# A soft-MoE transformer block on one core: the routing softmax of the first four experts handled ahead of the rest

## The chip, the cores and the metric

The kernel runs on one core of one Trainium2 chip. The metric is the device time of one execution in microseconds (us), the median of several runs. The engines are TensorE (PE in the profile, PEld for its weight loads), VectorE (DVE), ScalarE (ACT), GpSimd (POOL) and SyncE (SP), which issues the DMAs. Each works through its own list of instructions in order, and they wait for one another on semaphores.

## The reference

Everything is float32. 512 tokens (8 images of 64 patches) of width 192 pass through a patch projection, one attention layer with softmax within each image, and a soft mixture of 32 experts with 32 slots each:

```
h = tok(x);  h = h + attn(layernorm(h))
xn = l2norm(layernorm(h));  logits = xn @ (scale * l2norm(phi))       # 512 x (32 experts x 32 slots)
d_w = softmax(logits, over the 32 slots of an expert)
c_w = softmax(logits, over all 1024 slots)
slots = sum over the tokens of an image of d_w * xn   # per image
hid = gelu(slots @ w1 + b1);  eo = hid @ w2 + b2
out = h + c_w @ eo
```

## The kernel before, in words

The 512 tokens lie in NT = 4 tiles of 128 partitions (two images each). The 32 experts are worked in NG = 8 groups of EG = 4; GC = 128 is the number of logit columns of one group, so a tile has 1,024 logit columns, 128 of which belong to the first group ("near", in the change's words) and 896 to the others ("far").

The head runs once: patch projection (`tok`), LayerNorm (`stats1`, `pow1`, `norm1`), transposes (`t1`, `x1T`), keys, values, scores, softmax (`score_max`, `exps`, `prob_sums`), attention output and `residual` (which also takes the statistics for the second norm), `pow2`, `norm2`, the transposed tokens as a rounded high part and a low rest (`t2`, `xnT`, `xnT_lo`), phi normalised and transposed (`phi_squares`, `phi_sums`, `phi_pow`, `phi_factor`, `phi_scale`, `phi_T`, `phi_hi`, `phi_lo`), and the `logits`: ten matmuls of 512 columns per tile, five for each of two PSUM banks. VectorE then takes the maximum of each expert and subtracts it, all 1,024 columns of a tile in one instruction each (`less_max`, lines 661 and 662; for tile 3 in parts, `less_max_rest`), ScalarE takes exponentials (`logits`), VectorE sums those of the first group (`sums`), POOL multiplies (`first_dwn`), and TensorE forms the slots of the first group (`slots_first`, line 965), which ScalarE and VectorE split into high and low parts (`slots_hi_first`, `slots_lo_first`). The first FFN matmul (line 991) waits for those.

In the head the order of each engine's list is written out by hand. `turns` sorts all steps of an engine by a number given for each tile, so `(norm2, (26.2, 33.3, 38.3, 44.3,))` puts norm2 of tile 0 behind every step of VectorE with a smaller number. The numbers are only an order, not times that the hardware keeps.

Then each group runs in two halves of two experts (`body`, u = 0 and 1): `f1_pair` (lines 991 and 1007, w1 in high and low parts), Gelu on ScalarE (line 416), `h_split` on VectorE (lines 580 and 583), `f2` (lines 1046 and 1047), low halves copied by ScalarE (`eol`, line 521) and added by VectorE (`eot`, line 777), and a small DMA that gathers `eot` into `eog`. `combine(j)` (line 1060, 16 matmul passes) adds a group's outputs, weighted with `cwT`, into the PSUM tensor Y; it runs inside the next group, in the first half, between `f1_pair` and `f2`. The last group's combine runs at the end, its last expert apart, since it waits for the last DMA.

In group 0, POOL also forms the weights of group 1 (`dwn`, line 297), does the low part of w2 of expert 1 (line 310), and adds up the remaining exponentials by halving (`sums_rest`, line 323, out `tree` and `sE`). VectorE's `gates` (lines 745 to 751) wait for all of that; VectorE has `h_split` of expert 3 queued behind them. The low parts of the other first weights are `w1_first` (line 305) and `w2_first` (line 310), one POOL instruction of 1,152 columns each.

At the end VectorE adds Y to h (line 809, two tiles each time) and two DMAs write the output.

Of the kernel before, what the change touches and what calls it, by code (L numbers as in the profile page):

```python
# [31 lines left out]
WARM_UP = 10  # L32
SB = S // 2
# [13 lines left out]
def vit_block(nc, xT, wtokT, tokbias, wattnA, wattnC, phi, scale, b2, wts, out):  # L47
# [3 lines left out]
    with ctx:  # L51
# [75 lines left out]
        phCs = hl[:, 0, 0:4, :].rearrange("p t r -> p (t r)")  # L127
        prob = cws
# [30 lines left out]
        rest_up, rE1_up, rest_sum, tree_up = (sem(n) for n in ("rest_up", "rE1_up", "rest_sum", "tree_up"))  # L159
# [33 lines left out]

        def slot_bank(q, first=False):

            bank = (R[:, G, :], R[:, 2, :], Y[:, 0, :], Y[:, 1, :])[q] if first else R[:, SLOT_BANKS[q], :]
            return bank.rearrange("p (b n) -> p n b", b=4)
# [17 lines left out]
        def logit_banks(t):  # L215

            return (Y[:, :, :], R[:, 0:2, :], Y[:, :, :], EO[:, :, :])[t]
# [9 lines left out]
        def _(sp):  # L227
# [16 lines left out]
            def body(j, first, last):  # L244
                for i in range(EG):
                    e = j * EG + i
                    for r in range(2):


                        sp.wait_ge(eo_add, e * 2 + (r + 1))  # L250
                        if i == 0 and r == 0:
                            wait(sp, comb, j)
                        at = S * i + SB * r
                        sp.dma_start(eog[at:at + SB, :, :], eot[:, 2 * (i % 2) + r, :]).then_inc(eo_in[i], 16)
# [9 lines left out]
            for t in range(2):  # L264
                sp.wait_ge(fin_up, t + 1)
                sp.dma_start(out_v[:, 2 * t:2 * t + 2, :], xn[:, 2 * t:2 * t + 2, :]).then_inc(out_done, 16)
            sp.wait_ge(out_done, 32)

        @block.gpsimd
        def _(pool):  # L270
# [31 lines left out]
            def w1_first(e):  # L302

                pool.wait_ge(w1_hi, e + 1)
                nc.gpsimd.tensor_tensor(w1l[:, e, :], raw[:, e, 0:W1], w1h[:, e, :].bitcast(F32),
                                        ALU.subtract).then_inc(w1_lo, 1)

            def w2_first(e):
                pool.wait_ge(w2_hi, e + 1)
                nc.gpsimd.tensor_tensor(w2s[:, e, :, D:2 * D], raw[:, e, W1:W1 + W2].rearrange("p (t d) -> p t d", t=HT),  # L310
                                        w2s[:, e, :, 0:D].bitcast(F32), ALU.subtract).then_inc(w2_lo, 1)
# [19 lines left out]
            def first_dwn(t):  # L331
# [4 lines left out]
            turns((w1_first, (34.2, 37.5,)), (w2_first, (19.7,)), (pow1, (11.0, 13.4, 16.1, 22.4,)),  # L336
                  (phi_pow, (17.5,)), (pow2, (25.5, 31.8, 36.9, 41.5,)), (first_dwn, (40.2, 48.1, 49.0, 50.6,)))
# [26 lines left out]
        def _(act):  # L364
# [118 lines left out]
            def logits(t):  # L483

                act.wait_ge(lgm_up, t + 1)
                near = slice(0, GC if t == NT - 1 else E * S)
                nc.scalar.activation(pe_exp[:, t, near], pe_exp[:, t, near], ACT.Exp).then_inc(lge_up, 1)

            def logits_rest(_):
                act.wait_ge(rest_up, 1)  # L490
                nc.scalar.activation(pe_exp[:, NT - 1, GC:], pe_exp[:, NT - 1, GC:], ACT.Exp).then_inc(lge_up, 1)
# [5 lines left out]
            def gelu_table(_):  # L497
                nc.scalar.preload_act_table(ACT.Gelu)

            turns((fold_vo, (7.7,)), (phi_squares, (12.3, 14.9,)), (phi_scale, (19.6, 23.1,)),  # L500
                  (phi_hi, (26.0, 30.6,)), (x1T, (14.4, 17.3, 24.4, 29.0,)), (keys, (17.9, 22.3, 27.2, 32.1,)),
                  (values, (17.0, 21.0, 28.4, 32.6,)), (exps, (21.3, 25.0, 29.6, 35.6,)),
                  (pT, (22.8, 28.7, 31.8, 37.0,)), (xnT, (28.0, 36.6, 39.9, 45.5,)),
                  (spread, (27.7, 34.1, 40.3, 45.9,)), (logits, (38.5, 44.4, 47.3, 49.6,)),
# [654 lines left out]
```

## Time and profile before

| | us |
|---|---|
| median of 3 runs | 324.54 (324.01 to 324.83) |
| the profiled execution | 327.29 |
| its span, first to last instruction | 325.5 |

| engine | busy us | share |
|---|---|---|
| TensorE | 305.4 | 94% |
| VectorE | 249.6 | 77% |
| ScalarE | 224.1 | 69% |
| POOL | 64.0 | 20% |

The profiled execution is one run, 1.8 us longer than its span. "L583" is line 583 of the kernel. In a timeline a line holds one or several like instructions: start, duration, engine and line, operation, output and inputs, their number, and in brackets how long the engine stood idle before and who released it.

### The profile page before, as it was taken

Reading aid. Unit: us, or ns where it says so; the run is one execution under the profiler, and the core shown is the slowest. Engines: PE = TensorE matmul, PEld = TensorE weight load, DVE = VectorE, ACT = ScalarE, POOL = GpSimd, SP = SyncE. Lnnn points to the kernel's source line nnn. Section 1 sums busy time; section 2 is a strip of 40 time slices with the busy share of each in tenths; the row PEclk is TensorE's granted clock in tenths of the full one; section 3 lists DMA queues with packets and bytes.
Section 4 is the critical chain, followed back from the end, with each engine's and each line's share of the span. In section 5 each row is a group of like instructions: output and inputs, shape, how many; then the busy total and the mean of one; then the engine's idle time right before and its main releaser. Section 6 shows DMA issues by size and latency. Waiting matters only on the chain.

```text
span 325.5 us, 7591 instructions
## 1 busy us (share of the span) xinstructions
PE 305.4 (94%) x2604; PEld 284.5 (87%) x2604; DVE 249.6 (77%) x422; ACT 224.1 (69%) x485; POOL 64.0 (20%) x106
## 2 busy tenths in 40 slices
PE   8878886889989999999999999999999999999994
PEld 8777664788979999999999999999999999999992
DVE  1365978798996879777977898698969896978651
ACT  1268744693966778768785969596869686968630
POOL 1160531399650201020102010201020111000000
PEclk9997977999999999999999999999999999999996
DMA  6990000003746283737455554646373728281111
GB/s 205 402 409 20 1 2 0 0 2 106 235 123 220 67 272 96 249 116 223 156 183 161 179 187 152 193 146 206 133 218 132 231 110 241 98 289 54 36 38 60
DMA packets 20414, 48.41 MB, mean 149 GB/s; under 512 B 2381, under 2 KB 11245, under 8 KB 20398
## 3 DMA queue, kind: packets, MB, share of 16 engines
q1 hardware_dynamic: 20398, 48.21, 45.7%
q8 instruction: 9, 0.15, 0.2%
q14 instruction: 7, 0.06, 0.1%
HBM read 41.51 MB, written 0.39 MB: 129 GB/s over the span
## 4 chain that ended last, share of the span: by engine, by line
PE 83%; DVE 9%; DMA 3%; issue 2%; ACT 1%; POOL 1%; SPq 0%; DVEq 0%; ACTq 0%; POOLq 0%
PE R L1046 23%; PE R L991 22%; PE R L1007 11%; PE R L1047 10%; PE R L949 4%; PE Y L1060 4%; DMA pe_exp<-xT_dram 2%; DVE hl L583 2%; PE R L844 1%; DVE pe_exp L662 1%; DVE mE L661 1%; PE R L1078 1%; DVE hh L580 1%; DMA eog<-eot 1%; DVE phs L722 1%
## 5 line engine op out<-in xcount | busy, mean ns | idle before, releaser
L1046 PE MATMUL R<-w2s,hh 128*128 128x384 f32 x384 | 113.8, 364 | 3.2 <-issue 1.6
L1047 PE MATMUL R<-w2s,hl 128*128 128x192 f32 x384 | 96.2, 250 | 0.0
L416 ACT ACTIVATE hf<-R,raw 128x256 f32<-128x256 f32 x192 | 74.2, 507 | 27.7 <-PE R L1007 27.7
L1046 PEld LDWEIGHTS R<-w2s,hh 128*128 128x128 f32 x384 | 72.1, 188 | 7.2 <-issue 3.9
L1047 PEld LDWEIGHTS R<-w2s,hl 128*128 128x128 f32 x384 | 73.3, 191 | 0.0
L583 DVE TENSOR_TENSOR hl<-hf,hh 128x512 fp32r<-128x512 f32 x96 | 66.3, 718 | 2.6
L991 PE MATMUL R<-xABh,w1h 128*128 128x256 f32 x192 | 56.4, 294 | 1.5 <-DVE xABl L607 1.5
L991 PE MATMUL R<-xABl,w1h 128*128 128x256 f32 x192 | 54.2, 282 | 0.0
L991 PE MATMUL R<-xABh,w1l 128*128 128x256 f32 x192 | 54.1, 282 | 0.0
L570 DVE TENSOR_TENSOR w2s<-raw,w2s 128x1152 fp32r<-128x1152 f32 x30 | 42.1, 1404 | 10.1 <-ACT w2s L403 9.8
L580 DVE CAST hh<-hf 128x512 fp32r<-128x512 f32 x64 | 29.1, 455 | 24.8 <-ACT hf L416 24.8
L521 ACT ACTIVATE eol<-R 128x192 f32<-128x192 f32 x64 | 22.8, 356 | 32.4 <-PE R L1047 28.3
L565 DVE TENSOR_TENSOR w1l<-raw,w1h 128x1152 fp32r<-128x1152 f32 x30 | 41.1, 1371 | 1.3 <-ACT w1h L398 1.3
L991 PEld LDWEIGHTS R<-xABh,w1h 128*128 128x128 f32 x192 | 36.4, 190 | 4.1 <-issue 1.9
L398 ACT ACTIVATE w1h<-raw 128x1152 fp32r<-128x1152 f32 x32 | 39.2, 1226 | 0.0
L403 ACT ACTIVATE w2s<-raw 128x1152 fp32r<-128x1152 f32 x32 | 37.3, 1167 | 0.0
L991 PEld LDWEIGHTS R<-xABl,w1h 128*128 128x128 f32 x192 | 36.6, 190 | 0.0
L991 PEld LDWEIGHTS R<-xABh,w1l 128*128 128x128 f32 x192 | 36.6, 190 | 0.0
L297 POOL TENSOR_TENSOR cws<-pe_exp,gexp 128x128 f32 (+1 forms) x32 | 17.4, 572 | 89.1 <-PE R L1078 85.4
L297 POOL TENSOR_TENSOR dwn<-pe_exp,rE 128x128 f32 (+1 forms) x32 | 12.5, 415 | 85.8 <-PE R L949 69.2
L1007 PE MATMUL R<-xCh,w1h 64*128 64x256 f32 x192 | 28.8, 296 | 0.0
L1007 PE MATMUL R<-xCl,w1h 64*128 64x256 f32 x192 | 27.1, 279 | 0.0
(183 smaller groups left out, 454.5 us busy)
## 6 DMA issues: line engine op xcount, KB each, us to landing
raw<-wts_dram SPq DMA_DIRECT2D x32, 579.0 KB, 5.6
raw<-wts_dram SPq DMA_DIRECT2D x32, 576.0 KB, 4.0
eog<-eot SPq DMA_DIRECT2D x64, 96.0 KB, 3.0
pe_exp<-xT_dram SPq DMA_DIRECT2D x4, 384.0 KB, 7.8
phT<-phi_dram SPq DMA_DIRECT2D x1, 768.0 KB, 8.6
eog<-wtokT_dram SPq DMA_DIRECT2D x1, 576.0 KB, 6.3
wat<-wattnA_dram SPq DMA_DIRECT2D x1, 385.5 KB
out_dram<-xn SPq DMA_DIRECT2D x2, 192.0 KB, 2.0
```

The lines of the kernel that those rows point to most:

```text
L297: return nc.gpsimd.tensor_tensor(dst[:, t, :].rearrange("p (e s) -> p e s", s=S), pe_exp[:, t, bass.ds(j * GC, GC)].rearrange("p (e s) -> ...
L398: nc.scalar.activation(w1h[:, par, :], raw[:, slot, 0:W1], ACT.Copy).then_inc(w1_hi, 1)
L403: nc.scalar.activation(w2s[:, par, :, 0:D], raw[:, slot, W1:W1 + W2].rearrange("p (t d) -> p t d", t=HT), ACT.Copy).then_inc(w2_hi, 1)
L416: g = nc.scalar.activation(hf[:, at:at + ROWS], f1_bank_of(slot // 2, par, k)[:, m * ROWS:(m + 1) * ROWS], ACT.Gelu, bias=raw[:, slot, W1 ...
L565: nc.vector.tensor_tensor(w1l[:, par, :], raw[:, slot, 0:W1], w1h[:, par, :].bitcast(F32), ALU.subtract).then_inc(w1_lo, 1)
L570: nc.vector.tensor_tensor(w2s[:, par, :, D:2 * D], raw[:, slot, W1:W1 + W2].rearrange("p (t d) -> p t d", t=HT), w2s[:, par, :, 0:D].bitca ...
L580: nc.vector.tensor_copy(hh[:, par, 2 * k:2 * k + 2, :], hidden(par, k)).then_inc(h_hi, 1)
L583: nc.vector.tensor_tensor(hl[:, par, 2 * k:2 * k + 2, :], hidden(par, k), hh[:, par, 2 * k:2 * k + 2, :].bitcast(F32), ALU.subtract).then_ ...
L991: y = mm(tile_of(second, t), w[:, second, c], x[:, slot, :], start=(not second and p == 0 and t % 2 == 0), stop=(second == 1 and p == 2), ...
L1007: y = mm(tile_of(second, t), w[rows, second, c], x[rows, slot, :], start=(second == 1 and p == 0 and t in BANK_FIRST), stop=(second == 0 a ...
L1046: mm(bank[:, 0:2 * D], hh[:, par, t, rows], w2s[:, par, t, :], start=(t == 0), stop=False)
L1047: x = mm(bank[:, 0:D], hl[:, par, t, rows], w2s[:, par, t, 0:D], start=False, stop=(t == HT - 1))
```

## The change

- The first group's 128 logit columns of each tile (`less_near_max`, `near_exp`, `sums`) are treated alone, from PSUM. The 896 far columns are copied to SBUF by ScalarE (`far_copy`, two per tile), and VectorE's maximum and subtraction (`far_max`, `less_far_max`) and ScalarE's exponentials (`far_exps`) on them come later, in SBUF. The two halves of a tile's logits are steps of their own on TensorE. Other PSUM banks hold logits and first slots.
- POOL's first weight subtractions are cut into six instructions each. The one for w1 of expert 0 now stands where that for w2 of expert 0 stood.
- The scaling of phi's factor moves from VectorE to POOL (`phi_pow`). `residual` has one instruction less, and `t2` one matmul less: its second transpose takes 128 columns and so waits for ScalarE's `spread`.
- The DMA of phi is issued ahead of those of token tiles 2 and 3.
- The group sums of group 1 (`sums_next`) follow all slot parts.
- The last group takes `eog_last` and `cwT_last`, buffers of their own, and the combine of group 6 moves out of group 7's first half to the end, ahead of group 7's own. The last output addition and its DMA are in two parts.
- The orders of all engines in the head are written anew.

The diff, cut to its core:

```diff
+PIECES = 6
+        eog_last, cwT_last = phT, xT2[:, 0, :]
+        def first_slot_bank(q):
+            return Y[:, q, :] if q < 2 else R[:, 2 + q, :]
 def logit_banks(t):
-            return (Y[:, :, :], R[:, 0:2, :], Y[:, :, :], EO[:, :, :])[t]
+            return ((Y[:, 0, :], Y[:, 1, :]), (R[:, 0, :], R[:, 1, :]), (R[:, 4, :], R[:, 5, :]), (R[:, 3, :], R[:, 2, :]))[t]
...
-            for t in range(1, NT):
-                tokens_in(t)
+            tokens_in(1)
+            sp.dma_start(phT[:, :, :], phi).then_inc(phi_in, 16)
             sp.dma_start(scl[:, :], scale.partition_broadcast(P)).then_inc(scl_in, 16)
-            sp.dma_start(phT[:, :, :], phi).then_inc(phi_in, 16)
+            tokens_in(2)
+            tokens_in(3)
...
                 nc.gpsimd.tensor_tensor(pinv[:, :], pss[:, :], mhalf[:, :], ALU.pow).then_inc(pinv_up, 1)
+                pool.wait_ge(pinv_up, 1)
+                pool.wait_ge(scl_in, 16)
+                nc.gpsimd.tensor_tensor(phs[:, :], pinv[:, :], scl[:, 0:1].broadcast_to([P, PT]), ALU.mult).then_inc(phs_up, 1)
...
                 pool.wait_ge(w1_hi, e + 1)
-                nc.gpsimd.tensor_tensor(w1l[:, e, :], raw[:, e, 0:W1], w1h[:, e, :].bitcast(F32),
-                                        ALU.subtract).then_inc(w1_lo, 1)
+                for k in range(PIECES):
+                    c = slice(W1 // PIECES * k, W1 // PIECES * (k + 1))
+                    x = nc.gpsimd.tensor_tensor(w1l[:, e, c], raw[:, e, c], w1h[:, e, c].bitcast(F32), ALU.subtract)
+                x.then_inc(w1_lo, 1)
...
-            turns((w1_first, (34.2, 37.5,)), (w2_first, (19.7,)), (pow1, (11.0, 13.4, 16.1, 22.4,)),
-                  (phi_pow, (17.5,)), (pow2, (25.5, 31.8, 36.9, 41.5,)), (first_dwn, (40.2, 48.1, 49.0, 50.6,)))
+            turns((w1_first, (19.7, 34.9,)), (w2_first, (38.1,)), (pow1, (12.8, 15.1, 17.9, 23.1,)),
+                  (phi_pow, (18.1,)), (pow2, (25.8, 33.5, 37.5, 40.8,)), (first_dwn, (41.4, 46.3, 46.8, 50.0,)))
...
+            def near_exp(t):
                 act.wait_ge(lgm_up, t + 1)
+                nc.scalar.activation(pe_exp[:, t, 0:GC], pe_exp[:, t, 0:GC], ACT.Exp).then_inc(lge_up, 1)
+            def far_copy(step):
+                t, half = step // 2, 1 - step % 2
+                if half:
+                    act.wait_ge(lg_mm, 2 * t + 2)
+                else:
+                    act.wait_ge(lgm_up, t + 1)
+                n = slice(512, 1024) if half else slice(GC, 512)
+                nc.scalar.activation(pe_exp[:, t, n], logit_banks(t)[half][:, n.start - 512 * half:], ACT.Copy).then_inc(far_cp, 1)
+            def far_exps(t):
+                act.wait_ge(far_sub, t + 1)
+                nc.scalar.activation(pe_exp[:, t, GC:], pe_exp[:, t, GC:], ACT.Exp).then_inc(far_exp, 1)
...
+            turns((fold_vo, (9.3,)), (phi_squares, (12.1, 15.1,)), (phi_scale, (21.5, 23.4,)),
+                  (phi_hi, (27.7, 32.1,)), (x1T, (14.5, 19.6, 25.2, 25.9,)), (keys, (17.8, 24.7, 28.9, 30.0,)),
+                  (values, (21.1, 22.8, 35.0, 36.3,)), (exps, (20.1, 26.7, 31.1, 35.3,)),
+                  (pT, (23.1, 29.7, 33.3, 37.8,)), (xnT, (30.7, 38.4, 40.2, 43.1,)),
+                  (spread, (29.5, 34.8, 38.8, 42.3,)), (near_exp, (38.1, 44.6, 45.8, 48.5,)),
+                  (far_copy, (39.1, 39.7, 42.5, 45.2, 46.4, 47.1, 50.5, 52.5,)), (far_exps, (43.5, 49.6, 53.6, 56.1,)),
+                  (expert_max, (44.9, 53.0, 53.3, 57.0,)), (slots_hi_first, (51.2, 54.5,)), (gelu_table, (57.4,)),
+                  (lambda e: w1_split(e, e, e, 0), (18.3, 33.6,)), (lambda e: w2_split(e, e, e, 0), (36.7, 41.0,)))
...
-                link(nc.vector.tensor_scalar(ve[:, t:t + 1], mv[:, t, 1:2], L2_EPS2, L2_EPS2 * LN_EPS, ALU.mult, ALU.add))
-                nc.vector.scalar_tensor_tensor(pw[:, t:t + 1], mv[:, t, 1:2], float(D), ve[:, t:t + 1], ALU.mult,
-                                               ALU.max).then_inc(pw_up, 1)
+                nc.vector.tensor_scalar(pw[:, t:t + 1], mv[:, t, 1:2], float(D), L2_EPS2 * LN_EPS, ALU.mult,
+                                        ALU.max).then_inc(pw_up, 1)
...
+            def less_near_max(t):
+                if t == 0:
+                    dve.wait_ge(tok_mm, NT)
+                dve.wait_ge(lg_mm, 2 * t + 1)
+                lg = by_expert(logit_banks(t)[0], 0, EG)
+                link(nc.vector.tensor_reduce(mE[:, t, 0:EG], lg, AX.X, ALU.max))
+                nc.vector.tensor_tensor(by_expert(pe_exp[:, t, :], 0, EG), lg,
+                                        mE[:, t, 0:EG].unsqueeze(2).broadcast_to([P, EG, S]),
+                                        ALU.subtract).then_inc(lgm_up, 1)
+            def far_max(t):
+                dve.wait_ge(far_cp, 2 * t + 2)
+                nc.vector.tensor_reduce(mE[:, t, EG:], by_expert(pe_exp[:, t, :], EG, E), AX.X, ALU.max).then_inc(far_mx, 1)
+            def less_far_max(t):
+                dve.wait_ge(far_mx, t + 1)
+                lg = by_expert(pe_exp[:, t, :], EG, E)
+                nc.vector.tensor_tensor(lg, lg, mE[:, t, EG:].unsqueeze(2).broadcast_to([P, E - EG, S]),
+                                        ALU.subtract).then_inc(far_sub, 1)
...
+            turns((fold_qk, (7.8,)), (phi_sums, (17.8,)), (phi_lo, (29.1, 34.6,)),
+                  (stats1, (11.6, 13.9, 16.7, 21.7,)), (norm1, (13.5, 15.9, 23.1, 23.8,)),
+                  (score_max, (19.2, 26.1, 30.4, 33.5,)), (prob_sums, (21.2, 27.8, 33.4, 38.0,)),
+                  (residual, (24.5, 32.2, 36.1, 39.5,)), (norm2, (26.6, 34.2, 38.2, 41.8,)),
+                  (xnT_lo, (31.2, 39.1, 43.2, 44.4,)), (less_near_max, (37.4, 43.8, 45.1, 47.8,)),
+                  (sums, (38.6, 45.7, 46.3, 49.4,)), (far_max, (40.7, 46.7, 49.9, 53.6,)),
+                  (less_far_max, (42.2, 48.4, 51.4, 54.9,)), (token_max, (43.7, 51.1, 51.2, 54.7,)),
+                  (slots_lo_first, (52.7, 56.0,)), (sums_next, (57.6,)))
...
             def t2(t):
                 pe.wait_ge(xn2_up, t + 1)
-                mm(R[DC:P, t, 3 * P:4 * P], xnp[:, t, P:D], ident[:, :], start=True, stop=True)
-                transposes(R[:, t, 2 * P:4 * P], xnp, t, t2_mm)
+                nc.tensor.transpose(R[:, t, 2 * P:3 * P], xnp[:, t, 0:P], ident[:, :])
+                pe.wait_ge(xnp_up, t + 1)
+                nc.tensor.transpose(R[:, t, 3 * P:4 * P], xnp[:, t, P:2 * P], ident[:, :]).then_inc(t2_mm, 1)
...
+                  (logits, (36.1, 37.6, 39.6, 40.9, 43.8, 45.1, 46.3, 49.1,)),
+                  (slots_first, (47.6, 47.6, 47.6, 50.6,)))
...
-                    if u == 0 and not first:
+                    if u == 0 and not (first or last):
                         combine(j - 1, False)
...
+            combine(NG - 2, False)
             combine(NG - 1, True)
```

## Rows read from the trace of the kernel before

**Rows 1.** the page, granted TensorE clock in 40 slices of 8.1 us, tenths of full speed

```profile
PEclk9997977999999999999999999999999999999996
```

**Rows 2.** busy us of each engine, clock, DMA share in one stage of the loop

```profile
112.00:152.00 40.00, 40.00 (x378) 38.39 (x377) 32.27 (x50) 30.42 (x63) 3.46 (x8) 1.00 0.65 204
```

**Rows 3.** POOL's timeline, head and group 0: start us, duration, line, operation

```profile
18.51 1.65 POOL L283 TENSOR_TENSOR pinv<-pss,mhalf 128x8 f32<-128x8 f32 x1 [0.57 <-DVE pss L716]
20.12 2.62 POOL L310 TENSOR_TENSOR w2s<-raw,w2s 128x1152 fp32r<-128x1152 f32 x1
...
36.84 2.68 POOL L305 TENSOR_TENSOR w1l<-raw,w1h 128x1152 fp32r<-128x1152 f32 x1 [1.21 <-ACT w1h L398]
...
62.06 1.48 POOL L297 TENSOR_TENSOR dwn<-pe_exp,rE 128x128 f32<-128x128 f32 x4 [4.96 <-DVE rE L705]
...
83.74 0.55 POOL L323 TENSOR_TENSOR sE<-tree 128x24 f32<-128x24 f32 x1
...
90.67 3.30 POOL L297 TENSOR_TENSOR cws<-pe_exp,gexp 128x128 f32 x4 [1.03 <-PE Y L1078]
```

**Rows 4.** VectorE's timeline in the head

```profile
20.19 2.58 DVE L722 TENSOR_SCALAR phs<-pinv,scl 128x8 f32<-128x8 f32 x1 [1.76 <-POOL pinv L283]
...
27.13 0.42 DVE L641 SCALAR_TENSOR_TENSOR h<-R,arec,h 128x192 f32<-128x192 f32 x1 [0.18 <-PE R L913]
...
37.78 0.15 DVE L645 TENSOR_SCALAR ve<-mv 128x1 f32<-128x1 f32 x1
37.97 1.56 DVE L646 SCALAR_TENSOR_TENSOR pw<-mv,ve 128x1 f32<-128x1 f32 x1
...
39.94 1.23 DVE L661 TENSOR_REDUCE mE<-Y 128x32 f32<-128x1024 f32 x1
...
49.89 0.37 DVE L651 TENSOR_SCALAR xnp<-h,mv,pwr 128x192 f32<-128x192 f32 x1
...
52.57 0.41 DVE L738 TENSOR_TENSOR xABl<-R,xABh 128x256 fp32r<-128x256 f32 x1
...
56.12 0.29 DVE L693 TENSOR_REDUCE sE<-pe_exp 128x4 f32<-128x128 f32 x1 [0.38 <-ACT pe_exp L487]
```

**Rows 5.** TensorE's timeline in the head

```profile
25.27 0.33 PE L906 MATMUL R<-ident,cws 128*128 128x128 f32 x1 [2.87 <-ACT cws L471]
...
47.74 0.39 PE L935 MATMUL Y<-hh,xABl 128*128 128x512 f32 x1
...
54.03 0.63 PE L936 MATMUL R<-hl,xABh 128*128 128x512 f32 x1
...
60.71 0.36 PE L991 MATMUL R<-xABh,w1h 128*128 128x256 f32 x1 [1.54 <-DVE xABl L607]
```

**Rows 6.** ScalarE's timeline in the head

```profile
22.81 1.49 ACT L376 ACTIVATE phT<-phT,phs 128x192 f32<-128x192 f32 x4 [3.04 <-DVE phs L722]
...
35.59 1.17 ACT L398 ACTIVATE w1h<-raw 128x1152 fp32r<-128x1152 f32 x1
...
60.00 0.97 ACT L491 ACTIVATE pe_exp<-pe_exp 128x896 f32<-128x896 f32 x1
...
62.39 1.28 ACT L498 ACT_TABLE_LOAD   x1
64.10 2.30 ACT L416 ACTIVATE hf<-R,raw 128x256 f32<-128x256 f32 x6 [0.43 <-PE R L1007]
```

**Rows 7.** VectorE's timeline in group 0

```profile
84.76 0.74 DVE L745 RECIPROCAL rE<-sE 128x96 f32<-128x96 f32 x1
...
91.38 0.34 DVE L777 TENSOR_TENSOR eot<-R,eol 128x192 f32<-128x192 f32 x1
```

**Rows 8.** timeline of the tail, TensorE and VectorE

```profile
316.33 1.52 PE L1060 MATMUL Y<-eog,cwT 96*64 96x192 f32 x16
...
319.74 2.75 PE L1060 MATMUL Y<-eog,cwT 32*64 32x192 f32 x16 [1.89 <-DMA eog<-eot]
...
322.53 0.56 DVE L809 TENSOR_TENSOR xn<-Y,h 128x384 f32<-128x384 f32 x1 [0.72 <-PE Y L1060]
```

More of the change, by code:

```diff
@@ L263, in _ @@
             groups(sp, body)
[L264 to L267, printed above, removed]
+            for n, t in enumerate((slice(0, 2), slice(2, 3), slice(3, 4))):
+                sp.wait_ge(fin_up, n + 1)
+                sp.dma_start(out_v[:, t, :], xn[:, t, :]).then_inc(out_done, 16)
+            sp.wait_ge(out_done, 48)
         @block.gpsimd
@@ L498, in gelu_table @@
                 nc.scalar.preload_act_table(ACT.Gelu)
[L500 to L504, printed above, removed]
-                  (logits_rest, (53.8,)), (expert_max, (39.6, 48.3, 48.8, 54.8,)),
-                  (slots_hi_first, (52.5, 55.1,)), (gelu_table, (56.5,)),
-                  (lambda _: w1_split(0, 0, 0, 0), (32.9,)), (lambda _: w1_split(1, 1, 1, 0), (34.4,)),
-                  (lambda e: w2_split(e, e, e, 0), (18.4, 43.0,)))
+            turns((fold_vo, (9.3,)), (phi_squares, (12.1, 15.1,)), (phi_scale, (21.5, 23.4,)),
[6 more added lines that the diff above has]
+                  (lambda e: w1_split(e, e, e, 0), (18.3, 33.6,)), (lambda e: w2_split(e, e, e, 0), (36.7, 41.0,)))
             def body(j, first, last):
@@ L538, in body @@
                         act.wait_ge(cwT_mm, j + 1)
-                        wait(act, comb, j)
-                        nc.scalar.activation(cwT[:, :], Y[:, 1, :] if first else R[:, G, :], ACT.Copy).then_inc(cwT_up, 1)
+                        if not last:
+                            wait(act, comb, j)
+                        nc.scalar.activation(cwT_last if last else cwT[:, :], Y[:, 1, :] if first else R[:, G, :],
+                                             ACT.Copy).then_inc(cwT_up, 1)
                     if more:
@@ L1017, in f1_pair @@
                 wait(pe, gelu_bank, a * 3)
+                if first:
+                    pe.wait_ge(far_cp, 2 * NT - 1)
                 if u == 0:
@@ L1052, in combine @@
                 pe.wait_ge(cwT_up, j + 1)
+                weights, outputs = (cwT_last, eog_last) if last else (cwT, eog)
                 for experts in ((range(EG - 1), range(EG - 1, EG)) if last else (range(EG),)):
@@ L1059, in combine @@
                         half, at = L * (b % 2), D * ((b // 2) % 2)
-                        x = mm(Y[half:half + L, b // 4, at:at + D], cwT[rows, L * b:L * b + L], eog[rows, b, :],
+                        x = mm(Y[half:half + L, b // 4, at:at + D], weights[rows, L * b:L * b + L], outputs[rows, b, :],
                                start=False, stop=last and experts[-1] == EG - 1, skip_group_check=True)
```

116 lines of the change are left out of this document (39 added, 77 removed).

## The prediction

> **What bounds the kernel now.** I read the page's clock line first, then the stages, then the queues of the engines in order of time. From about 97 us to 312 us TensorE is never idle: the stage from 112 to 152 us is 40.00 us of matmul in 40.00 us at full clock [rows 2], and the other stages of this kind look the same. Nothing in the change touches that loop, so every microsecond must come from the head (to the first FFN matmul at 60.71 us [rows 5]), from group 0 behind it, or from the tail. In the clock line the granted clock is below full in the head and at the end [rows 1].
>
> In the head the end is set by VectorE's queue, with three kinds of loss. First, two tiny operations of VectorE sit out a whole POOL instruction: phs, eight columns, took 2.58 us while POOL's w2 subtraction ran, and pw, one column, took 1.56 us beside POOL's w1 subtraction, where the single-column operation next to it took 0.15 [rows 3, 4]. Second, the max and the subtraction over all 1,024 logits of a tile cost 1.23 us each, and tile 3's norm2 (0.37 us) comes only behind those of tile 1, at 49.89 us [rows 4]. Third, TensorE, left idle by this, runs the logits at half clock: a 512-column matmul has 0.63 us in its row for tile 3, where one of tile 2 at full clock has 0.39 [rows 5].
>
> In the tail TensorE waits 1.89 us for the last small DMA, and then its 16 matmuls take 2.75 us; the 16 like ones just before the wait took 1.52 us [rows 8].
>
> **The head, step by step.** The phi factor goes to POOL: pinv took 1.65 us there [rows 3]; it started at 18.51, behind VectorE's phi sums, which the new order puts ahead of norm1(2) and so about 0.5 us earlier; followed by a product of some 0.55 on POOL (the time of its other smallest operations), phs is ready at 20.2 instead of 22.77. Phi must now have landed earlier; its DMA is moved past tiles 2 and 3 (0.77 MB, about 2 us at the rate in this stage), which their matmuls, due after 14 and 18 us, hide with about a microsecond to spare. POOL then does the first w1 subtraction in six pieces. A piece of 192 columns I price between 0.37 us (the 128-column products, four in 1.48) and 0.82 (four in 3.30, beside VectorE's own work) [rows 3]; I take 0.48, scaled from the first, 2.9 us for six, against 2.62 whole. So the pow of tile 3 ends at 23.65 and norm1(3), which stands ahead of residual(0) on VectorE, ends at 24.05: residual(0) starts there instead of 27.13 [rows 4], 3.1 us earlier.
>
> Next landmark, norm2(2). It waits for POOL's pow2(2), now behind w1_first(1), which waits for ScalarE's w1_split(1). Between the start of phi_scale (22.81) and the end of a w1 split (36.76) ScalarE took 13.95 us before [rows 6]; the new order does the same work there less one exps and two values (1.35 us), so 12.6 us: 20.2 + 12.6 = 32.8. Add 2.9 for the pieces and 0.55 for the pow: norm2(2) at 36.3. The pw stall is gone too: pw is a single-column operation with one SBUF input now, like the one that ran in 0.15 us beside the same POOL instruction [rows 4].
>
> The Trainium skill (SBUF — State Buffer, Who interferes with whom) says that a VectorE operation with two SBUF inputs, or in a mode that uses both ports, and a GpSimd one that reads SBUF exclude each other for the whole instruction. The 2.58 us row agrees. By it the six pieces let VectorE in after one piece, and it speaks against the far subtraction, whose inputs both lie in SBUF now; by the order of turns no POOL work is due beside the first three of these.
>
> From 36.3 us on VectorE's queue is full, and its work is the bound: two norm2 (0.4 each), one residual (0.42 and three short statistics behind it, 1.2), three xnT_lo (1.25), three near maxima with subtraction (0.29 + 0.29 + gap, 1.9), four sums (2.0), three token maxima (0.5), and three far maxima and three far subtractions of 896 columns, 1.1 each by scaling the 1.23 of 1,024 columns (6.6) [rows 4]: 14.25 us. Two of the first slot subtractions (0.9) follow and TensorE starts: 36.3 + 14.25 + 0.9 + 0.15 = 51.6. The far copies (ScalarE, about 1.0 us a tile) are hidden: ScalarE's own work up to here is some 4 us shorter than VectorE's. So are TensorE's logits, as long as the clock is full. I add 1.1 us for matmuls at half clock on the path (four to five of them, 0.24 us each by the two rows) and take T0 = 52.7 (51.4 to 54.5), against 60.71: 8.0 us gained.
>
> **Group 0 gives some back.** Work that stood before T0 stands behind it now. (a) ScalarE: the last far copy (0.45), two expert maxima, far_exps(2), then the rest of the slots, far_exps(3), and only then the Gelu table (1.28 us). The exponentials of 896 columns are 0.97 each [rows 6]. Added up, the table is loaded at T0 + 5.3 where it was at 63.67 = T0 + 3.0; the first Gelu at T0 + 5.3 where it was T0 + 3.4: 1.9 us. (b) VectorE: far max, far subtraction and token max of tile 3 (2.4 us) stand before the second slot part, which then ends at T0 + 4.2; TensorE needs it at T0 + 4.7, so it just hides. sums_next ends at T0 + 5.2 where it ended at T0 + 1.3. (c) POOL starts group 1's weights by that: 3.9 us later. Its trees ended at 84.29 = T0 + 23.6, and VectorE reached the gates at 84.76: 0.5 us of slack [rows 3, 7]. The pieces add 0.7. So POOL ends at about T0 + 28 and VectorE, itself 1.2 to 1.9 us later than before (the less where POOL's whole w2 subtraction no longer blocks its first cast), waits for it some 2.5 us. Behind the gates are queued h_split(3), the w1 split and the add after which TensorE restarted at 91.7 [rows 7], and on TensorE the gate and weight transposes. Before, TensorE restarted at T0 + 31.1. If POOL is in time the loss is 1.2; if it is 4.5 late all of it comes through, 4.2 to 4.5. I take 3.2.
>
> **The tail.** Group 6's combine leaves the busy part of group 7 (1.5 us for 16 matmuls [rows 8]) and fills TensorE's wait for the last DMA: the end of the FFN matmuls moves up by 1.5. TensorE's gap shrinks from 1.89 to 0.5 us, so the last 16 matmuls run in 1.5 instead of 2.75: 1.25. The last addition is split into two of one tile each (0.36 each, an estimate, for one of 0.56 [rows 8]), a loss of 0.15; its second DMA is half as large, which I cost at nothing. Together 2.6 (1.3, if the clock falls all the same, to 2.9).
>
> **Sum.** 8.0 − 3.2 + 2.6 = 7.4 us against the profiled execution: 327.29 − 7.4 = 319.9. The median of the runs is 324.54, 2.75 below the profiled execution. Where those 2.75 us lie isn't visible. If they are spread, the new median is 324.54 − 7.4 = 317.1; if they lie in half-clock stretches that the change removes, it is 319.9. I take the side of the first, 317.6.
>
> **Rivals.**
> R1, better: VectorE's bound holds (T0 = 51.6), and POOL comes in time for the gates: 9.1 − 1.2 + 2.6 = 10.5, 314.0. For it: no VectorE operation of the new order waits long in the trace of before. Against: 0.5 us of slack cannot take 3.9.
> R2, the head's gain is used up behind it: half clock at the start of the FFN too (TensorE idles 2.7 us before T0 by my order; after 2.87 us the clock fell, after 1.54 it did not [rows 5]), POOL 4.5 late, T0 = 54.5: 6.2 − 5.0 + 2.0 = 3.2, 321.3.
> R3, slower: the pieces. If one costs 1.0 us instead of 0.48 (POOL's fixed cost under contention; the nearest row is 0.82), each six are 3.1 us longer. Three stand ahead of a pow on POOL with VectorE's queue behind it, in turn pow1(3), pow2(2), pow2(3), and the fourth ahead of the trees: 4 × 3.1 = 12.4 against 7.4, so 329.5. At 0.8 us it is 1.9 × 4 = 7.7, and the time stays; from there on it decides. The uncontended 0.37 speaks against it.
> R4, the change doesn't do what it says: the far work leaves the path of the first slots but VectorE's queue, in order, still carries three quarters of it (6.6 us), and with waits for ScalarE's copies T0 comes at 57 only; with 3.2 and 2.6 that is 3.1, 321.4, near R2.
>
> **How the numbers follow.** Forecast 0.60, R1 0.14, R2 and R4 together 0.18, R3 0.08, of which 0.05 is slower and 0.03 the same. Under 0.3% (1.0 us) a measurement of this kernel can't tell a change from none. Faster 0.91, same 0.04, slower 0.05. The range reaches from R1 to R2: 313.8 to 321.6; the bounds of T0 and of group 0 lie inside.
>
> **What would show it.** The phs operation at about 20 us on POOL; residual(0) near 24, norm2(2) near 36, no VectorE operation of a few columns above 0.6 us; first FFN matmul at 52.7; the Gelu table behind T0 by 4 us; VectorE idle before the gates, released by POOL's sE; the restart of the second half of group 0 at T0 + 34; a last combine of 1.5 us at full clock. The forecast is wrong if POOL's pieces take over 0.6 us, if the steady loop shows TensorE idle, or if TensorE starts the FFN at half clock and the first Gelus wait for it.

## The result and the profile after

| | before | after |
|---|---|---|
| median | 324.41 us (324.01 to 324.83, 4 runs) | 322.32 us (322.21 to 322.54, 4 runs) |
| ratio, 95% interval | | 0.9936 (0.9919 to 0.9953) |
| span of the profiled execution | 325.5 us | 320.6 us |
| first FFN matmul, profiled | 60.71 us | 50.51 us |

The change makes the kernel faster by 2.1 us, where 6.9 were forecast (317.6 us, from the median of 324.54 known then), outside the stated range. Timed again beside 23 more executions of the kernel before, the ratio is 0.9957 (0.9935 to 0.998). Of those 23, four took 326.8 to 328.0 us and are left out of the ratio as slow, the others took 320.9 to 325.0; the profiled execution of 327.29 us, from which the prediction started, was a slow one too.

The head came out near the sum worked out, and better than the value taken. VectorE's and ScalarE's timelines of the changed kernel, to be held against [rows 4] and [rows 6]:

```profile
23.56 0.38 DVE L649 TENSOR_SCALAR xn<-h,mv,rstd 128x192 f32<-128x192 f32 x1 [1.54 <-POOL rstd L298]
23.85 0.41 DVE L668 SCALAR_TENSOR_TENSOR h<-R,arec,h 128x192 f32<-128x192 f32 x1
...
35.88 0.58 DVE L677 TENSOR_SCALAR xnp<-h,mv,pwr 128x192 f32<-128x192 f32 x1
```

```profile
54.19 1.28 ACT L524 ACT_TABLE_LOAD   x1
```

residual(0) starts at 23.85 (24.05 forecast), norm2(2) at 35.88 (36.3). The Gelu table is loaded at 55.47, 5.0 us behind the first FFN matmul (5.3 forecast).

POOL's timeline, against [rows 3]:

```profile
19.50 0.20 POOL L294 TENSOR_TENSOR phs<-pinv,scl 128x8 f32<-128x8 f32 x1
19.66 3.36 POOL L318 TENSOR_TENSOR w1l<-raw,w1h 128x192 fp32r<-128x192 f32 x6
...
55.33 1.71 POOL L308 TENSOR_TENSOR dwn<-pe_exp,rE 128x128 f32<-128x128 f32 x4 [7.47 <-DVE rE L728]
57.00 5.10 POOL L326 TENSOR_TENSOR w2s<-raw,w2s 128x192 fp32r<-128x192 f32 x6
...
79.94 0.23 POOL L340 TENSOR_TENSOR sE<-tree 128x24 f32<-128x24 f32 x1
82.50 2.66 POOL L308 TENSOR_TENSOR cws<-pe_exp,gexp 128x128 f32<-128x128 f32 x4 [2.32 <-DVE gexp L768]
```

phs takes 0.20 us. The six w1 pieces take 3.36 us, and the six pieces of w2 in group 0 take 5.10, where the whole instruction took 2.23. That row of the kernel before, in POOL's timeline:

```profile
63.50 2.23 POOL L310 TENSOR_TENSOR w2s<-raw,w2s 128x1152 fp32r<-128x1152 f32 x1
```

The last sE ends at 80.17, 29.7 us behind the first FFN matmul; before it was 23.6. VectorE waits for it, and TensorE behind VectorE. VectorE's timeline there, and then the view of waits for TensorE between 50 and 110 us (engine and line, what it waited for: us in total, times, longest):

```profile
80.28 0.75 DVE L762 RECIPROCAL rE<-sE 128x96 f32<-128x96 f32 x1 [3.44 <-POOL sE L340]
...
86.90 0.34 DVE L793 TENSOR_TENSOR eot<-R,eol 128x192 f32<-128x192 f32 x1
```

```profile
PE Y L1094 <- POOL cws L308: 2.1, 1, 2.1
PE R L1004 <- DVE xABl L634: 1.7, 1, 1.7
```

The chain that ended last shows what follows: start, duration, what.

```profile
85.21 1.11 PE Y L1094 x4
...
87.34 0.66 PE R L1061
88.00 0.16 PE R L1062
88.16 0.37 PE R L1061
...
94.38 2.35 PE R L1004 x18
```

TensorE restarts the second half of group 0 at 87.34, behind the addition of VectorE at 86.90. The pair of steps that takes 0.29 us at full clock takes 0.53 until 91.4: the clock has fallen in the waits, and the clock line of the page has a dip here, its second one behind that at the start of the FFN.

```profile
PEclk9999997999779999999999999999999999999999
```

The tail, TensorE's timeline, against [rows 8]:

```profile
312.34 1.52 PE L1076 MATMUL Y<-eog,cwT 128*64 128x192 f32 x16
313.69 1.47 PE L1076 MATMUL Y<-phT,xT 96*64 96x192 f32 x16
315.95 1.52 PE L1076 MATMUL Y<-phT,xT 32*64 32x192 f32 x16 [0.79 <-DMA phT<-eot]
```

Group 6's combine and the first part of group 7's run back to back, the wait for the last DMA is 0.79 instead of 1.89 us, and the last 16 matmuls take 1.52 us.

### The profile page after: what moved, and what is told of

It is laid out like the page before. It is cut to its first block, busy times and chain, and to the rows that moved or that the text cites. A ratio compares the mean times of both kernels' runs of the same rounds, so it can differ in the third digit from the quotient of the medians.

```text
span 320.6 us, 7609 instructions
## 1 busy us (share of the span) xinstructions
PE 303.5 (95%) x2596; PEld 283.4 (88%) x2596; DVE 244.9 (76%) x422; ACT 227.3 (71%) x496; POOL 68.2 (21%) x127
## 4 chain that ended last, share of the span: by engine, by line
PE 66%; POOL 12%; DVE 7%; DMA 5%; issue 4%; ACT 3%; SPq 1%; DVEq 0%; ACTq 0%; POOLq 0%
PE R L1061 21%; PE R L1004 18%; PE R L1062 9%; PE R L1020 9%; POOL tree L340 4%; PE Y L1076 3%; PE R L962 3%; DMA pe_exp<-xT_dram 3%; POOL w2s L326 3%; POOL w1l L318 2%; DMA eog<-eot 2%; DVE pe_exp L705 1%; PE R L1094 1%; DMA phT<-eot 1%; POOL sE L340 1%
## 5 line engine op out<-in xcount | busy, mean ns | idle before, releaser
L1061 PE MATMUL R<-w2s,hh 128*128 128x384 f32 x384 | 115.8, 368 | 3.0 <-issue 1.2
L1061 PEld LDWEIGHTS R<-w2s,hh 128*128 128x128 f32 x384 | 73.2, 191 | 7.3 <-issue 3.4
L1062 PEld LDWEIGHTS R<-w2s,hl 128*128 128x128 f32 x384 | 74.4, 194 | 0.0
L1004 PE MATMUL R<-xABh,w1h 128*128 128x256 f32 x192 | 57.1, 298 | 1.7 <-DVE xABl L634 1.7
L1004 PE MATMUL R<-xABl,w1h 128*128 128x256 f32 x192 | 54.9, 286 | 0.0
L1004 PE MATMUL R<-xABh,w1l 128*128 128x256 f32 x192 | 54.8, 285 | 0.0
L597 DVE TENSOR_TENSOR w2s<-raw,w2s 128x1152 fp32r<-128x1152 f32 x30 | 42.0, 1398 | 10.2 <-ACT w2s L420 9.9
L1004 PEld LDWEIGHTS R<-xABh,w1h 128*128 128x128 f32 x192 | 37.2, 194 | 4.3 <-issue 2.1
L1004 PEld LDWEIGHTS R<-xABl,w1h 128*128 128x128 f32 x192 | 37.3, 194 | 0.0
L1004 PEld LDWEIGHTS R<-xABh,w1l 128*128 128x128 f32 x192 | 37.3, 194 | 0.0
```

The lines of the kernel that those rows point to most:

```text
L597: nc.vector.tensor_tensor(w2s[:, par, :, D:2 * D], raw[:, slot, W1:W1 + W2].rearrange("p (t d) -> p t d", t=HT), w2s[:, par, :, 0:D].bitca ...
L1004: y = mm(tile_of(second, t), w[:, second, c], x[:, slot, :], start=(not second and p == 0 and t % 2 == 0), stop=(second == 1 and p == 2), ...
L1061: mm(bank[:, 0:2 * D], hh[:, par, t, rows], w2s[:, par, t, :], start=(t == 0), stop=False)
L1062: x = mm(bank[:, 0:D], hl[:, par, t, rows], w2s[:, par, t, 0:D], start=False, stop=(t == HT - 1))
```

## The experiments

Each was timed beside the kernel before, and the ratios are to it. The edits are cut to their core. "Below the changed kernel" is a difference of medians, from its 322.32 us; taken from the ratios (0.9936 and 0.9957 for the changed kernel) such a difference comes out up to 1.6 us smaller, since executions of the kernel before spread by 4 us.

**The kernel before, profiled again.** No edit.

> The kernel before, unchanged, profiled once more. The first profiled execution took 327.29 us, 2.9 above the median. Theory A (the excess lay in half-clock stretches of the head that a typical run does not have): this execution takes 324 to 325 us, and its first FFN matmul starts at 57.5 to 59 us instead of 60.71. Theory B (the excess lies elsewhere, spread or in the loop): the first FFN matmul starts at 60.5 to 60.9 again.

It took 324.31 us, its span is 322.5, and its first FFN matmul starts at 57.81. So the first profiled execution, on which the prediction was built, was longer than this one by 2.9 us, in the head. The number is that of theory A, the mechanism for the most part another. The timelines of VectorE, POOL and TensorE in this execution, against [rows 4], [rows 3] and [rows 5]:

```profile
20.34 0.23 DVE L722 TENSOR_SCALAR phs<-pinv,scl 128x8 f32<-128x8 f32 x1 [1.76 <-POOL pinv L283]
...
24.96 0.42 DVE L641 SCALAR_TENSOR_TENSOR h<-R,arec,h 128x192 f32<-128x192 f32 x1
```

```profile
20.45 2.63 POOL L310 TENSOR_TENSOR w2s<-raw,w2s 128x1152 fp32r<-128x1152 f32 x1
```

```profile
24.82 1.32 PE L864 MATMUL Y<-ident,phT 128*128 128x128 f32 x8
...
57.81 0.35 PE L991 MATMUL R<-xABh,w1h 128*128 128x256 f32 x1 [1.54 <-DVE xABl L607]
```

phs takes 0.23 us instead of 2.58: here it started 0.11 us before POOL's whole subtraction, there 0.07 us behind it. residual(0) follows at 24.96 instead of 27.13. Who gets in first seems to hang on when ScalarE has done the high part of w2: at 20.38 here, after pinv (20.30), and at 19.77 there, before it (20.16). In a third profile with the old order (the next run) the high part was done at 20.15, before pinv (20.43), and phs took 2.58 again. So 2.2 of the 2.9 us are this stall and what queues behind it.

The other 0.7 us are half clock, as theory A has it. In the first profile TensorE idled 2.87 us behind the stall [rows 5], and the next transposes of phi ran at half clock, where they have full clock here. TensorE's timeline in the first profile:

```profile
27.31 1.91 PE L864 MATMUL Y<-ident,phT 128*128 128x128 f32 x8
```

From residual(0) to residual(1) it is 6.46 us there, 5.74 here, and 5.72 in the third profile, which had the stall but full clock at this place (the eight transposes took 1.32). The half clock in tile 3's logits is there in both executions of the kernel before.

**The tail alone,** on the kernel before.

```diff
+        eog_last, cwT_last = phT, xT2[:, 0, :]
...
-                    if u == 0 and not first:
+                    if u == 0 and not (first or last):
                         combine(j - 1, False)
...
+            combine(NG - 2, False)
             combine(NG - 1, True)
```

> The kernel before with the tail of the change alone (own buffers for the last group, group 6's combine moved to the end, last addition in two). By the prediction's third term 2.6 us faster than before, ratio 0.992; by the two profiles (last f2 matmul 1.2 us earlier against the loop, tail 1.05 shorter) 2.3 us, 0.993. A rival, in which the tail gives nothing because the last DMA bounds it, expects 0.998 or more. If it measures 2.3 or more, head and group 0 of the change together give nothing in the median, since the whole change is worth 2.1.

321.23 us, ratio 0.9939 (0.9909 to 0.997): about 2.0 us. Within the intervals this is the whole gain of the change. Its profiled execution is the one with the stall of phs; it took 323.50 us, 2.3 above the median.

**Head and group 0 alone:** the changed kernel with the old tail.

```diff
-            combine(NG - 2, False)
...
-                    if u == 0 and not (first or last):
+                    if u == 0 and not first:
```

> The changed kernel with the tail of the kernel before. The tail alone gave 2.0 us (0.9939) and the whole change 2.1 (0.9936), so by addition head and group 0 give nothing: ratio 0.998 to 1.001, although the first FFN matmul starts at 50.5 us, 7 us before that of a typical run of the kernel before. A rival (tail and head share a gain, so that each alone would give it) expects 0.995 or less.

323.89 us, ratio 1.0034 (1.0000 to 1.0068). Its first FFN matmul starts at 50.58, and in the median nothing of that reaches the end.

The profiled execution took 322.74 us, 1.1 below that median, and it shows what half clock behind the gates costs. Against the first FFN matmul POOL's last sE ends as late as in the changed kernel (29.7 us) and TensorE restarts at the same time (36.8 us), but here the clock is full behind the restart. TensorE's timelines of the changed kernel and of this run, restart and first FFN matmul of group 1:

```profile
87.34 0.66 PE L1061 MATMUL R<-w2s,hh 128*128 128x384 f32 x1 [1.02 <-issue]
...
94.31 0.38 PE L1004 MATMUL R<-xABh,w1h 128*128 128x256 f32 x1
```

```profile
87.42 0.41 PE L1060 MATMUL R<-w2s,hh 128*128 128x384 f32 x1 [1.48 <-issue]
...
92.47 0.38 PE L1003 MATMUL R<-xABh,w1h 128*128 128x256 f32 x1
```

The same work takes 6.97 us there and 5.05 here: 1.9 us. In this run the clock was low earlier, from 66.7 to 73.0 us. That only made VectorE reach the gates later, where it waits for POOL all the same (0.54 us instead of 3.44).

**The changed kernel again.**

> The changed kernel itself, timed once more beside the kernel before, since single executions of the latter spread over 321 to 328 us. If the first measurement was representative the ratio is 0.992 to 0.995 again; if the spread of the kernel before fell well or badly for it, up to 0.002 off.

322.47 us, ratio 0.9957 (0.9935 to 0.998), a little above the 0.992 to 0.995 expected of a representative first measurement, and the same picture: VectorE waits 3.46 us for sE, the first FFN matmul is at 50.82.

**POOL's w2 subtraction of expert 1 in the head.**

```diff
-                  ... (w2_first, (38.1,)), ...
+                  ... (w2_first, (38.1, 50.3,)), ...
...
-                    w2_first(1)
```

> The changed kernel with POOL's w2 subtraction of expert 1 taken out of group 0 and put into POOL's idle time in the head, behind the last first_dwn. Theory P (POOL's lateness for the gates returns the head's gain): the trees start some 5 us earlier, VectorE's 3.4 us wait for sE ends, TensorE no longer waits 2.1 us for the class weights, and the half clock behind that wait goes; 3.5 to 5 us faster than the changed kernel, about 318 us, ratio to before 0.980. Theory V (VectorE's own queue in group 0 is the bound, POOL only beside it): under 1 us faster, ratio 0.991 or more.

316.46 us, ratio 0.9802 (0.9764 to 0.984): 5.9 us below the changed kernel, somewhat more than theory P asked for (by the ratios it is 4.3 to 5.0, within it). POOL's and VectorE's timelines:

```profile
47.82 3.78 POOL L326 TENSOR_TENSOR w2s<-raw,w2s 128x192 fp32r<-128x192 f32 x6
...
75.26 0.56 POOL L340 TENSOR_TENSOR sE<-tree 128x24 f32<-128x24 f32 x1
```

```profile
76.28 0.74 DVE L761 RECIPROCAL rE<-sE 128x96 f32<-128x96 f32 x1
```

The six pieces take 3.78 us in a stretch in which POOL was idle, sE is ready at 75.82, and VectorE enters the gates at 76.28 without a wait. TensorE restarts 32.6 us behind the first FFN matmul instead of 36.8: 4.2 us of the gain are there already. The half clock behind the gates, 1.9 us, is gone too: the page has full clock in all 40 slices. Theory V falls.

**POOL's sums of tiles 0 and 1 in the head instead.**

```diff
+            def far_tree(t):
+                pool.wait_ge(far_exp, t + 1)
+                sums_rest(t)
...
+                  ... (far_tree, (51.0, 54.0,)))
...
-                    for t in range(NT):
+                    for t in range(2, NT):
                         sums_rest(t)
```

> The changed kernel with POOL's halving sums of token tiles 0 and 1 moved into POOL's idle time of the head, behind the last first_dwn; the w2 subtraction stays in group 0, in pieces. Theory P: another way to have POOL in time gives the same: sE is ready by 72 us, no wait at the gates, 315.5 to 317.5 us, ratio 0.980. Rival (the far subtractions, whose two inputs lie in SBUF, collide with POOL's reads in the head): each less_far_max of tiles 2 and 3 grows by up to 1 us and the first FFN matmul moves from 50.5 to 51.5 or later, about 317 to 318 us.

316.62 us, ratio 0.979 (0.9767 to 0.9814). Another way to have POOL in time gives the same: VectorE enters the gates without a wait. The collision that its rival named is there, and small. VectorE's timeline:

```profile
49.23 1.28 DVE L709 TENSOR_TENSOR pe_exp<-pe_exp,mE 128x896 f32<-128x896 f32 x1
...
52.83 1.38 DVE L709 TENSOR_TENSOR pe_exp<-pe_exp,mE 128x896 f32<-128x896 f32 x1
```

The far subtractions of tiles 2 and 3 take 1.28 and 1.38 us, where they take 1.08 in the changed kernel. The first FFN matmul is at 51.45, but the whole head of this execution is later by 0.7 us from residual(0) on; against residual(0) it comes 0.2 us later than in the changed kernel.

**The w2 subtraction of group 0 in one instruction,** in its place.

```diff
-            def w2_first(e):
+            def w2_first(e, PIECES=PIECES):
...
-                    w2_first(1)
+                    w2_first(1, 1)
```

> The changed kernel with POOL's w2 subtraction of expert 1 in group 0 in one instruction instead of six, at the same place. In the changed kernel the six took 5.10 us, the one took 2.23 before. Theory P1 (the pieces, taking turns with VectorE's two-input operations, are a good part of POOL's lateness): POOL's last sE ends 2 to 3 us earlier, VectorE's wait at the gates falls from 3.4 to about 1, 2 to 3.5 us faster, ratio to before near 0.985. Theory P2 (the late start, 3.5 us behind, is what counts, and a whole instruction blocks VectorE's first casts instead): VectorE's first cast or low part takes over 1.5 us, less than 1 us faster, 0.990 to 0.993.

319.54 us, ratio 0.9875 (0.985 to 0.99): 2.8 us below the changed kernel. POOL's timeline, then VectorE's:

```profile
58.00 2.67 POOL L326 TENSOR_TENSOR w2s<-raw,w2s 128x1152 fp32r<-128x1152 f32 x1
...
78.72 0.55 POOL L340 TENSOR_TENSOR sE<-tree 128x24 f32<-128x24 f32 x1
```

```profile
58.82 2.14 DVE L607 CAST hh<-hf 128x512 fp32r<-128x512 f32 x1 [0.23 <-ACT hf L433]
...
79.75 0.74 DVE L762 RECIPROCAL rE<-sE 128x96 f32<-128x96 f32 x1
```

Both parts of the expectation are seen: VectorE's second cast is held up (2.14 us), but POOL's sE ends 27.8 us behind the first FFN matmul (51.52) instead of 29.7, and the wait at the gates is gone. Against the first FFN matmul TensorE restarts 1.55 us earlier than in the changed kernel (35.28 for 36.83), and the clock is full behind the restart. So the pieces in group 0 cost about 1.6 us by themselves, and the rest of the gain goes with the clock, which the run with the head alone had at full level with the pieces in place.

**All pieces whole.**

```diff
-PIECES = 6
+PIECES = 1
```

> The changed kernel with PIECES = 1: all four first subtractions of POOL in one instruction each. Theory P1 (pieces are dear, 0.56 us each in the head and 0.85 in group 0, and nothing in the new order needs them, as the two operations that a whole instruction held up are gone or have one column): the first FFN matmul starts 0.5 to 1 us earlier, group 0 as in the run with the whole w2 alone (319.5), 318.5 to 319.5 us, ratio 0.983 to 0.987. Rival (whole instructions hold up VectorE in the head again): an operation of VectorE in the head takes over 1.2 us, and the time is above 319.5.

320.02 us, ratio 0.9862 (0.9821 to 0.9902). Group 0 gains as in the run before, but the head loses: the rival to theory P1 is right. The timelines of VectorE, POOL and TensorE:

```profile
35.96 2.27 DVE L677 TENSOR_SCALAR xnp<-h,mv,pwr 128x192 f32<-128x192 f32 x1
```

```profile
35.48 2.63 POOL L326 TENSOR_TENSOR w2s<-raw,w2s 128x1152 fp32r<-128x1152 f32 x1
```

```profile
52.34 0.36 PE L1004 MATMUL R<-xABh,w1h 128*128 128x256 f32 x1 [1.89 <-DVE xABl L634]
```

norm2 of tile 2, 192 columns, takes 2.27 us instead of 0.58: it issued 0.48 us behind POOL's whole subtraction. The first FFN matmul comes at 52.34, 1.8 us later, 0.1 of it there at residual(0) already. So in the head the pieces are worth some 1.7 us, where in group 0 they cost the time that the run before gave back.

**Full clock at the start of the FFN.**

```diff
+                if t == NT - 1:
+                    for _ in range(7):
+                        mm(R[:, 0, 0:P], ones[:, :], ones[:, :], start=True, stop=True)
```

> The changed kernel with seven small matmuls on TensorE behind the last first slots, into a bank that is free, to fill its idle 1.75 us before the first FFN matmul. Theory C (the half clock at the start of the FFN costs the time): F1 runs at full clock, some 1.6 us shorter, and the whole is 1 to 1.6 us faster, ratio 0.989 to 0.990. Theory V or P (ScalarE's Gelu table and then VectorE or POOL are the bound): F1 is shorter, but the time stays within 0.3 us, ratio 0.993 to 0.994.

TensorE's timeline at the start of the FFN (0.28 us for a matmul of 256 columns, where the changed kernel has 0.41):

```profile
49.14 1.83 PE L983 MATMUL R<-ones 128*128 128x128 f32 x14
...
51.13 0.28 PE L1007 MATMUL R<-xABl,w1h 128*128 128x256 f32 x1
```

The FFN starts at full clock, and the time is 322.44 us, that of the changed kernel (322.32, and 322.47 when run again), where theory C asked for 1 us less. The ratio is 0.9994 (0.9966 to 1.0023). The half clock at this place costs nothing: TensorE restarts behind the gates 36.8 us after the first FFN matmul, as in the changed kernel.

**The two stalls alone removed,** on the kernel before: phs on POOL, pw in one instruction with one input.

```diff
+                nc.gpsimd.tensor_tensor(phs[:, :], pinv[:, :], scl[:, 0:1].broadcast_to([P, PT]), ALU.mult).then_inc(phs_up, 1)
...
+                nc.vector.tensor_scalar(pw[:, t:t + 1], mv[:, t, 1:2], float(D), L2_EPS2 * LN_EPS, ALU.mult,
+                                        ALU.max).then_inc(pw_up, 1)
...
-            turns(... (phi_factor, (19.3,)), ...
```

> The kernel before with two things of the change: the phi factor computed on POOL, and the pw value in one instruction of VectorE with one input; POOL's subtractions stay whole and the orders stay. Theory H1 (the two waits for a whole POOL instruction, 2.4 and 1.4 us, lie on the path of the head): the first FFN matmul starts 2.5 to 4 us earlier than the 57.8 of a typical run, ratio 0.988 to 0.992. Theory H2 (the head is bound by VectorE's order and the full-width maxima behind them): under 1.5 us earlier, ratio over 0.995.

322.61 us, ratio 0.9968 (0.9946 to 0.9989), first FFN matmul at 56.98: 0.8 us before that of the second profile. H2 is right: against an execution in which phs does not stall, there is little to remove, only the stall of pw (1.57 us in that second profile).

**VectorE's addition first,** with w2 in the head.

```diff
+                    if first:
+                        add_low(0, 0)
                     if more:
                         w1_split(a + 2, 0, nxt, grp)
-                    add_low(0, 0)
+                    if not first:
+                        add_low(0, 0)
```

> The run with w2 of expert 1 in the head (316.5 us, 0.980), and in group 0 VectorE adds the low half of the finished expert before it subtracts w1, not behind. Twice in group 0 TensorE's second expert waits for that addition, which stood behind a w1 subtraction of 1.35 us. Theory V2 (with POOL out of the way VectorE's order is the bound): the waits before 66.5 and 83.3 us shrink by 1.3 each, 2 to 2.7 us faster, about 314 us, ratio 0.973. Rival (the low parts of the Gelu outputs are late as well, so the wait only changes its name): under 1 us faster.

317.28 us, ratio 0.9801 (0.9778 to 0.9824): nothing gained, against theory V2. VectorE arrives earlier at the gates, and POOL is late again. VectorE's timeline:

```profile
77.54 0.75 DVE L761 RECIPROCAL rE<-sE 128x96 f32<-128x96 f32 x1 [1.00 <-POOL sE L340]
```

The order has a price of its own behind the restart: the next addition now stands behind both w1 subtractions, and TensorE waits 1.04 us for it.

**Both:** w2 and the sums of tile 0 in the head, and the addition first.

> The changed kernel with POOL's w2 subtraction of expert 1 and the halving sums of tile 0 both in the head, and VectorE's addition ahead of the w1 subtraction in group 0. The addition alone gave nothing beside the early w2 (317.3 against 316.5), and its profile showed VectorE waiting 1.0 us for POOL's sE again. Theory PV (both bound in turn): with one tile's sums out of group 0 (about 4.5 us of POOL) that wait ends and the earlier additions tell: 313.5 to 315.5 us, ratio 0.969 to 0.976. Rival (VectorE's total work in group 0 is the bound whatever the order): 316 to 317 us, 0.978 to 0.981.

315.07 us, ratio 0.9726 (0.9687 to 0.9765), the best of all, 7.2 us below the changed kernel. That fits theory PV, by which the two bounds act in turn: VectorE enters the gates without a wait, 24.3 us behind the first FFN matmul, where it entered at 25.6 with w2 alone in the head. Both moves of POOL without the new order were not run.

## Why the prediction missed

Three sections of the span, from the chain and the timelines: first FFN matmul, first FFN matmul of group 1 (97.01, 94.02 and 94.38 us by the chain, 0.07 less in the timelines), end of the span.

| us | before, first profile | before, second profile | after | gain to the first / second | forecast |
|---|---|---|---|---|---|
| head | 60.71 | 57.81 | 50.51 | 10.2 / 7.3 | 8.0 |
| group 0 | 36.3 | 36.2 | 43.9 | −7.6 / −7.7 | −3.2 |
| loop and tail | 228.5 | 228.5 | 226.2 | 2.3 / 2.3 | 2.6 |
| sum | 325.5 | 322.5 | 320.6 | 4.9 / 1.9 | 7.4 |

**The step that failed is (c) of group 0,** "POOL ends at about T0 + 28 and VectorE ... waits for it some 2.5 us", summed with its like to 3.2 us and bounded at 4.5. The mechanism, its place and its chain were right: sums_next late, POOL late, gates, h_split(3), the addition. Three sizes were off.
- The pieces. They were priced 0.7 us above the whole instruction and took 2.9 more (5.10 against 2.23): each stands beside VectorE's operations with two SBUF inputs; that the two take turns piece by piece is my reading, and the rows give only the lengths. The upper bound that I had written down myself, 0.82 a piece from the row beside VectorE's work, is 4.9 us for six, nearly what was measured (0.85); I took the uncontended value in a stretch that the same rows show as contended. The prediction's own sign of being wrong, a piece above 0.6 us, came true here. Making it whole gave 2.8 us back, some 1.6 of them by the earlier restart.
- The sum of lateness. POOL's end came 6.1 us later against the first FFN matmul: 3.5 from the late start (3.9 forecast), 2.9 from the pieces, 0.3 back. The late start was not removed in a run of its own. VectorE was at the gates at T0 + 26.3, 2.3 us later than before (1.2 to 1.9 forecast), and waited 3.44. It entered them 5.7 us later than before, and all of that came through: TensorE restarted at T0 + 36.8, not 34.3. I had taken 3.2 between a loss of 1.2 and one of 4.5.
- What comes behind the wait. TensorE lost another 1.9 us to half clock after it (36.8 − 31.1 = 5.7, of 7.6). No term of mine had that. I looked for half clock at the start of the FFN (R2), where it did occur and cost nothing, not behind the gates. The run of the head alone prices it: the same restart, full clock behind it, and group 1 1.9 us earlier.

**The second step that failed is the base.** "If they are spread, the new median is 317.1; if they lie in half-clock stretches that the change removes, it is 319.9. I take the side of the first." They lay in the head, 2.2 us in a stall that the change removes, 0.7 in half clock behind that stall: the phs operation, priced at 2.6 us on the path, stalls in some executions and not in others. The other side named the right number (319.9) for a reason that holds for a quarter of it, half clock. With 319.9, 4.4 us more for group 0 (7.6 for 3.2) and 2.2 less for the better head it would have been 322.1; measured is 322.3. That they come so close is partly luck, as the median and the profiled executions differ by up to 3 us.

**The head** was mis-sized the other way. The queue sum gave 51.6, and I added 1.1 for half clock on the path; the clock stayed full through all logits and TensorE started at 50.51, below my lower bound of 51.4. norm2(2) came 0.4 us earlier than forecast, and the queue behind it took 14.6 us instead of 15.3. POOL's product also took 0.20 instead of 0.55. And a VectorE operation ends in its row some 0.1 us behind the start of the next (23.56 + 0.38 against 23.85), which a sum of row durations leaves out.

**The tail** came out near its size: 2.3 in the profile, 2.0 alone, for 2.6.

**The rivals.** R2 named the outcome, a gain used up behind the head, with 321.3 against the measured 322.3. Of its three parts POOL's lateness held; the late start of the FFN did not, and the half clock there came and cost nothing. R1's condition (POOL in time) is what the runs with w2 or the sums moved made true: 316.5, not 314.0. R3's price of a piece was half right, in group 0 alone. R4 falls: the far work did not hold T0.

## What to carry to other kernels

When work is moved behind a point to reach that point sooner, follow the engine with the most slack too: here POOL, at 20% busy, had 0.5 us of slack at one join, and all that the head gained on an execution without the stall (7.3 us) was lost behind it (7.7). Cutting a GpSimd instruction into pieces helps where VectorE has small operations that would be held up by the whole, and hurts where VectorE streams two-input operations beside it and GpSimd's end is what counts; choose per place, and better still put it where GpSimd is idle. Before a term is built on one stall of one profiled execution, look at a second profile.

## What the runs showed of the hardware

A port stall can be a race. The same instruction took 0.23 or 2.58 us in two executions of the same program, by whether it started 0.11 us before or 0.07 us behind a POOL instruction of 2.62 us. The Trainium skill (SBUF — State Buffer, Who interferes with whom) has it that "Issue order, not op shape, decides who blocks"; both executions agree, and so does the third profile.

A VectorE tensor_scalar of 192 columns with its scale and offset in SBUF, 0.38 us alone, waited for POOL's whole instruction (2.27 us), while one of a single column took 0.15 beside it [rows 4]. The Trainium skill (VectorE: DVE Perf Modes, What auto-detection actually checks) says that an operation with a single source goes into the mode that uses both ports if source and destination are in SBUF and their outermost dimensions larger than one are both even or equal. An even 192 columns meet that, and a single column has no such dimension; the stall fits, though 0.38 us for 192 columns is no faster than the two-input addition of the same width (0.36).

TensorE's clock fell to its lower level at the wait of 1.75 us (start of the FFN) and at the 2.1 us wait behind the gates, and did not at the wait of 1.96 us in the run with w2 in the head. In the run of the head alone it fell at 66.7 us, at a wait of 0.91 us that followed ones of 0.61 and 0.18 us. Whether it falls differs from execution to execution at the same place: in the run of the head alone the FFN starts at full clock after 1.73 us of idling, in the changed kernel at half clock after 1.75. TensorE's timelines of the changed kernel, of the head alone and of the run with w2 in the head:

```profile
50.51 0.55 PE L1004 MATMUL R<-xABh,w1h 128*128 128x256 f32 x1 [1.75 <-DVE xABl L634]
50.86 0.41 PE L1004 MATMUL R<-xABl,w1h 128*128 128x256 f32 x1
```

```profile
50.58 0.36 PE L1003 MATMUL R<-xABh,w1h 128*128 128x256 f32 x1 [1.73 <-DVE xABl L632]
50.78 0.28 PE L1003 MATMUL R<-xABl,w1h 128*128 128x256 f32 x1
```

```profile
50.71 0.36 PE L1003 MATMUL R<-xABh,w1h 128*128 128x256 f32 x1 [1.96 <-DVE xABl L633]
```

A 256-column matmul takes 0.41 us at the lower level and 0.28 at the upper one.
